# The attention loop of an audio-tower kernel: pipeline depth, engine order, and the tiling of its products

**Profile.** The page is one execution under the profiler, slowest core; times in us unless marked ns, Lnnn a source line. Parts: engine busy times, 40 slices in busy tenths (PEclk is TensorE's granted clock), DMA queues, the critical chain, the costliest instruction groups (busy, mean ns, idle before and its releaser), DMA issues. The chain is left out here.

```text
span 502.7 us, 10802 instructions
## 1 busy us (share of the span) xinstructions
PE 410.0 (82%) x3978; PEld 287.1 (57%) x3978; DVE 366.5 (73%) x803; ACT 242.9 (48%) x395; POOL 212.2 (42%) x160
## 2 busy tenths in 40 slices
PE   8967899999999999857533107998999999999993
PEld 3734677676677766645422003665666758485762
DVE  0856888999889899886788854675767677675641
ACT  1912566655556665422500003947375665849450
POOL 3070334434433343323960053082838374653613
PEclk9555999999999999985555556998999999999998
DMA  8950000000000000000031034062628281726303
GB/s 215 320 168 1 2 12 13 11 21 10 10 10 10 10 10 10 22 12 11 2 112 62 0 99 154 1 191 62 166 88 210 52 245 21 231 35 216 43 3 40
DMA packets 24590, 36.65 MB, mean 73 GB/s; under 512 B 2961, under 2 KB 20626, under 8 KB 23954
## 3 DMA queue, kind: packets, MB, share of 16 engines
q1 hardware_dynamic: 18290, 26.96, 16.2%
q0 software_dynamic: 6144, 8.52, 9.2%
q10 hardware_dynamic: 128, 0.79, 0.8%
HBM read 27.81 MB, written 8.45 MB: 72 GB/s over the span
## 5 line engine op out<-in xcount | busy, mean ns | idle before, releaser
L350 POOL TENSOR_TENSOR ph<-pT,ph 128x1024 f16<-128x1024 f32 x31 | 65.9, 2127 | 121.0 <-ACT pT L1139 90.6
L1278 POOL DMA_INDIRECT out<-parts,token_of x32 | 71.1, 2222 | 85.0 <-DVE parts L1061 82.6
L656 PE MATMUL ring<-kT,wh 128*128 128x512 f16 x384 | 87.5, 387 | 1.4 <-DVE kT L1045 1.4
L1236 ACT ACTIVATE xwin<-ring,b1e 128x512 f16<-128x512 f32 x64 | 44.0, 687 | 61.2 <-PE ring L656 59.9
L1050 DVE TENSOR_TENSOR xwin<-pT,xwin 128x512 f16<-128x512 f32 x64 | 43.9, 691 | 38.7 <-ACT pT L1241 38.6
L656 PEld LDWEIGHTS ring<-kT,wh 128*128 128x128 f16 x384 | 37.6, 99 | 45.8 <-issue 3.2
L1271 POOL DMA_INDIRECT got<-token_rows,token_of x32 | 35.7, 1115 | 46.4 <-issue 46.1
L1241 ACT ACTIVATE pT<-ring,b1e 128x512 f32<-128x512 f32 x64 | 43.5, 679 | 0.0
L675 PE MATMUL ring<-wh,xwin 128*128 128x256 f16 x384 | 43.2, 273 | 0.0
L787 DVE TENSOR_REDUCE negmax<-ring 128x8 f32<-128x1024 f32 x32 | 39.0, 1220 | 1.6 <-PE ring L493 1.6
L675 PEld LDWEIGHTS ring<-wh,xwin 128*128 128x128 f16 x384 | 37.5, 98 | 4.4
(11 more groups left out here) (207 smaller groups left out, 952.5 us busy)
## 6 DMA issues: line engine op xcount, KB each, us to landing
stage<-in_w SPq DMA_DIRECT2D x16, 1024.0 KB, 7.8
stage<-in_wdT SPq DMA_DIRECT2D x3, 1024.0 KB, 12.4
token_rows<-rows SPq DMA_DIRECT2D x1, 2112.0 KB, 7.9
out<-resid SPq DMA_DIRECT2D x16, 128.0 KB, 1.7
b<-in_b SPq DMA_DIRECT2D x1, 1024.0 KB, 6.2
xwin<-in_xwin ACTq DMA_DIRECT2D x2, 384.0 KB, 7.8
got<-token_rows,token_of POOLq DMA_INDIRECT x32, 3.7
out<-parts,token_of POOLq DMA_INDIRECT x32, 4.6
```

The costliest lines, as they stand in the source:

```text
L350: e.tensor_tensor(ph[:, 1, h, :], pT[:, h, :], ph[:, 0, h, :], ALU.subtract).then_inc(p_lo[half], 1)
L656: x = mm(o, W1[p][i][:, k, f * P:(f + 1) * P], gT[j][:, k, :], start=n == 0, stop=n == len(split_terms) - 1)
L1236: sc.activation(hid[0][:, f, :], h1, ACT.Relu, bias=bias, scale=1.0 / WSCALE).then_inc(hid_hi, 1)
L1278: gp.indirect_dma_start(out_rows, bass.IndirectOffsetOnAxis(ap=token_of[:, e, t:t + 1], axis=0), contrib[:, t, :], None, compute_op=ALU.ad ...
```

**Old kernel.**

| what | value |
|---|---|
| time, median of 3 runs | 499.93 us (499.76 to 500.29) |
| time of the profiled execution | 504.46 us |
| its span in the profile | 502.7 us |
| TensorE matmul busy | 410.0 us (82%) |
| VectorE busy | 366.5 us (73%) |
| ScalarE busy | 242.9 us (48%) |
| GpSimd busy | 212.2 us (42%) |
| mean granted TensorE clock | 0.871 of full speed |

**Task.**

```python
def _L0_attn_ref(x, Wq_down, Wk_down, Wv_down, Wq_up_c, Wq_up_e, Wk_up_c, Wk_up_e, Wv_up, Wc):
    ...
    q_lat = (x @ Wq_down).reshape(b, t, H, L)
    ...
    v = jnp.einsum('bthl,ld->bhtd', v_lat, Wv_up)
    cos, sin = _rope_cache(t, DHE)
    q = jnp.concatenate([q_c, _apply_rope(q_e, cos, sin)], axis=-1)
    k = jnp.concatenate([k_c, _apply_rope(k_e, cos, sin)], axis=-1)
    scale = 1.0 / math.sqrt(DH)
    scores = jnp.einsum('bhqd,bhkd->bhqk', q, k) * scale
    causal = jnp.tril(jnp.ones((t, t), dtype=bool))
    scores = jnp.where(causal[None, None], scores, -jnp.inf)
    att = jax.nn.softmax(scores, axis=-1)
    y = jnp.einsum('bhqk,bhkd->bhqd', att, v)
    y = y.transpose(0, 2, 1, 3).reshape(b, t, c)
    return y @ Wc
...
h = _L0_tok_ref(x, ...)
h = h + _L0_attn_ref(_layernorm(h, axis=-1), ...)
h = h + _L0_ffn_ref(_layernorm(h, axis=-1), ...)
```

**Patch.** The loop is deeper: step s of the new loop works on batches from s+3 (first norm) to s-4 (statistics for the second norm), in 22 steps from -3 to 18 on TensorE of which the first and last do part of the work. The order of the work within a step is new on each engine. The rest, by part:

- Heads lie in pairs on rows 0 to 63 and 64 to 127. `kT` is no longer padded with zeros for the other head of the pair; a score product is two products of 64 rows each, into the two banks of a `ring` tile. The product with `pick` is cut in the same way.
- The causal mask of whole blocks of 8 keys comes from 16 columns of `parts` that were zeros (`later_block`, with values of 32768); the rest of it is added in tiles of 32 by 32 on the diagonal.
- The exponentials and the values stay float32, with no high and low parts. The value product has `vv` (32 columns) as the stationary operand; four heads go to the four strips of 32 partitions of `v_ps`. The result lies transposed; it is copied by ScalarE (`yT`) and transposed back (`back`).
- The first norm, and the copy of the high parts of k, go from VectorE to ScalarE; ScalarE copies all of `kT`, VectorE only `qT`.
- Of the loop's work GpSimd keeps none.

```diff
+BLOCK, FAR = 8, 32768.0
+TILE = 32
+def place(h):
+    return h // 8 * 8 + h % 2 * 4 + h % 8 // 2
...
-        kT = [sb(f"kT{i}", [P, HP, 2, P], F16) for i in range(2)]
-        vv = [sb(f"vv{i}", [P, 2, H, DH + 1], F16) for i in range(2)]
+        kT = [sb(f"kT{i}", [P, HP, P], F16) for i in range(2)]
         negmax = sb("negmax", [P, H])
         mst = sb("mst", [P, P], BF16)
         mT = sb("mT", [P, P], BF16)
         pT = sb("pT", [P, H, P])
-        ph = sb("ph", [P, 2, H, P], F16)
-        lift = sb("lift", [P, 1])
+        hot = sb("hot", [P, 2, NB, P], F16)
+        vv = [hot[:, i, 0:NB // 2].rearrange("p b q -> p (b q)").bitcast(F32).rearrange("p (h d) -> p h d", h=H)
+              for i in range(2)]
+        yT = sb("yT", [P, 4, P])
...
-        def low_p(e, b, half):
-            e.wait_ge(p_hi[half], at(b, 1))
-            e.wait_ge(exp_done[half], at(b, 1))
-            h = slice(8 * half, 8 * half + 8)
-            e.tensor_tensor(ph[:, 1, h, :], pT[:, h, :], ph[:, 0, h, :], ALU.subtract).then_inc(p_lo[half], 1)
...
+                pe.wait_ge(q_parts, at(b, 1))
+                pe.wait_ge(k_parts, at(b, 1))
+                pe.wait_ge(xT_lo, upto(b, 3))
+                pe.wait_ge(v_saved, at(b, 1))
                 split = flat(parts[:, :, :])
-                for bank, first in ((front, 0), (qk_ps, HP)):
+                for bank, first in ((tail, 0), (front, HP)):
                     o = bank[:, :].bitcast(F16)
                     for i in range(HP):
                         x = tr(o[:, i * P:(i + 1) * P], split[:, (first + i) * P:(first + i + 1) * P], ident_h[:, :])
                 x.then_inc(qkT_ready, 1)
+            def parity_banks(half):
+                return [ring[half][:, c * 512:(c + 1) * 512] for c in range(2)]
+            def pair_products(left, right, half):
+                for j in range(4):
+                    i = 4 * half + j
+                    for c, o in enumerate(parity_banks(half)):
+                        rows_of = slice(SLOT * c, SLOT * (c + 1))
+                        mm(o[:, j * P:(j + 1) * P], left[rows_of, i, :], right[rows_of, i, :],
+                           start=j == 0, stop=False, skip_group_check=True)
+            def diagonal(left, right, half):
+                for i in range(P // TILE):
+                    t = slice(TILE * i, TILE * (i + 1))
+                    for o in parity_banks(half):
+                        x = mm(o[t, :].rearrange("q (h k) -> q h k", h=4)[:, :, t], left[t, t],
+                               right[t, t].unsqueeze(1).to_broadcast([TILE, 4, TILE]), start=False, stop=True,
+                               skip_group_check=True)
+                return x
             def scores_for_max(b, p, half):
                 pe.wait_ge(exp_done[half], b)
-                pe.wait_ge(kT_even_saved, at(2 * b, half + 1))
-                pe.wait_ge(kT_odd_saved, at(2 * b, half + 1))
+                pe.wait_ge(kT_saved, at(2 * b, half + 1))
                 pe.wait_ge(qT_saved, at(2 * b, half + 1))
-                for c in range(2):
-                    o = ring[half][:, c * 512:(c + 1) * 512]
-                    for j in range(2):
-                        i = 4 * half + 2 * c + j
-                        mm(o[:, j * 2 * P:(j + 1) * 2 * P], qT[p][:, i, :], flat(kT[p][:, i, :, :]),
-                           start=j == 0, stop=False, skip_group_check=True)
-                    x = mm(o.rearrange("q (h k) -> q h k", h=4), ident_bf[:, :],
-                           mask_qk[:, :].unsqueeze(1).to_broadcast([P, 4, P]), start=False, stop=True,
-                           skip_group_check=True)
-                x.then_inc(S_ready[half], 1)
+                pair_products(qT[p], kT[p], half)
+                diagonal(ident_bf, mask_qk, half).then_inc(S_ready[half], 1)
             def max_t(b):
                 pe.wait_ge(mst_ready, at(b, 1))
+                pe.wait_ge(yT_saved, b)
                 tr(mT_ps, mst[:, :], ident_bf[:, :]).then_inc(mT_ready, 1)
             def scores_t(b, p, half):
-                if not half:
-                    pe.wait_ge(mT_saved, at(b, 1))
+                pe.wait_ge(mT_saved, at(b, 1))
                 pe.wait_ge(row_maxed[half], at(b, 1))
-                for c in range(2):
-                    o = ring[half][:, c * 512:(c + 1) * 512]
-                    for j in range(4):
-                        i = 4 * half + 2 * c + j // 2
-                        mm(o[:, j * P:(j + 1) * P], kT[p][:, i, j % 2, :], qT[p][:, i, :],
-                           start=j == 0, stop=False, skip_group_check=True)
-                    for j in range(4):
-                        mm(o[:, j * P:(j + 1) * P], pick[:, 8 * half + 4 * c + j, :], mT[:, :],
+                pair_products(kT[p], qT[p], half)
+                for j in range(4):
+                    for c, o in enumerate(parity_banks(half)):
+                        rows_of = slice(SLOT * c, SLOT * (c + 1))
+                        mm(o[:, j * P:(j + 1) * P], pick[rows_of, 8 * half + 4 * c + j, :], mT[rows_of, :],
                            start=False, stop=False, skip_group_check=True)
-                    x = mm(o.rearrange("q (h k) -> q h k", h=4), ident_bf[:, :],
-                           mask_kq[:, :].unsqueeze(1).to_broadcast([P, 4, P]), start=False, stop=True,
-                           skip_group_check=True)
-                x.then_inc(T_ready[half], 1)
+                diagonal(mask_qk, ident_bf, half).then_inc(T_ready[half], 1)
             def values(b, p, half):
-                pe.wait_ge(p_lo[half], at(b, 1))
-                pe.wait_ge(v_lo, at(b, 1))
-                pe.wait_ge(h2_ready, b)
+                pe.wait_ge(exp_done[half], at(b, 1))
+                if half == 0:
+                    pe.wait_ge(v_saved, at(b, 1))
+                    pe.wait_ge(h2_ready, at(b, -1))
                 for h in range(8 * half, 8 * half + 8):
-                    o = tail[:, 32 * h:32 * h + DH + 1]
-                    mm(o, ph[:, 0, h, :], vv[p][:, 0, h, :], start=True, stop=False)
-                    mm(o, ph[:, 0, h, :], vv[p][:, 1, h, :], start=False, stop=False)
-                    x = mm(o, ph[:, 1, h, :], vv[p][:, 0, h, :], start=False, stop=True)
+                    g, j = divmod(h, 4)
+                    x = mm(v_ps[32 * j:32 * j + 32, g * P:(g + 1) * P], vv[p][:, h, :], pT[:, place(h), :],
+                           start=True, stop=True, skip_group_check=True)
                 x.then_inc(pv_done[half], 1)
+            def back(b):
+                pe.wait_ge(yT_saved, at(b, 1))
+                pe.wait_ge(rope_done, upto(b, 4))
+                if isinstance(b, int):
+                    pe.wait_ge(ynT_saved, b)
+                for g in range(4):
+                    x = tr(qk_ps[:, g * P:(g + 1) * P], yT[:, g, :], ident[:, :])
+                x.then_inc(back_ready, 1)
...
             def out_proj(b):
                 pe.wait_ge(ynT_saved, at(b, 1))
+                pe.wait_ge(mT_saved, upto(b, 3))
+                if isinstance(b, int):
+                    pe.wait_ge(yT_saved, upto(b, 2))
+                    pe.wait_ge(h2_ready, b)
                 for k in range(CT):
-                    x = mm(tail[:, C:2 * C], ynT[:, k, :], wc[:, k, :], start=k == 0, stop=k == CT - 1)
+                    x = mm(v_ps[:, 0:C], ynT[:, k, :], wc[:, k, :], start=k == 0, stop=k == CT - 1)
                 x.then_inc(attn_ready, 1)
...
+            def step(s, p):
+                if runs(s, -1):
+                    scores_for_max(at(s, -1), 1 - p, 1)
+                if runs(s, -2):
+                    values(at(s, -2), p, 0)
+                    values(at(s, -2), p, 1)
+                if runs(s, 1):
+                    qk(at(s, 1), 1 - p)
+                if runs(s, -1):
+                    max_t(at(s, -1))
+                if runs(s, 0):
+                    qk_t(s)
+                if runs(s, -1):
+                    scores_t(at(s, -1), 1 - p, 0)
+                    scores_t(at(s, -1), 1 - p, 1)
+                if runs(s, -2):
+                    back(at(s, -2))
+                if runs(s, -3):
+                    out_proj(at(s, -3))
+                if runs(s, 0):
+                    scores_for_max(s, p, 0)
+                if runs(s, 1):
+                    v(at(s, 1), 1 - p)
+                if runs(s, -2):
+                    yn_t(at(s, -2))
+                if runs(s, 3):
+                    xhat_t(at(s, 3))
+            for s in range(-3, 5):
+                if s == 0:
+                    pe.wait_ge(bf_ready, 1)
+                step(s, s % 2)
+            with pe.Fori(5, NB - 4, 2) as s:
+                step(s, 1)
+                step(s + 1, 0)
+            for s in range(NB - 3, NB + 2):
+                step(s, s % 2)
...
-            def split_qk(b):
-                ve.wait_ge(rope_done, at(b, 1))
-                ve.wait_ge(qkT_ready, b)
-                k = qk[:, H:, :]
```

(228 more changed lines are left out.)

151 lines of the change are left out of this document (46 added, 105 removed).

**Estimate beforehand.** The prediction took the loop to be bound by TensorE, with VectorE close behind: 33 us gained over 16 steps, less 15 for the deeper pipeline, net 18, hence 482 us, between 468 and 500 8 times in 10.

**Outcome.** The kernel now needs 8.0% less time.

The kernel after takes 460.77 us (median of 4 runs, 459.84 to 462.34) against 500.11 us before: a ratio of 0.9197, 95% interval 0.9165 to 0.923, or 39.3 us less.

A forecast was written before the change was run, and what follows sets the result against it.

The forecast's parts named there:

- Small tiles run together: TensorE in the loop: 64-row products 1.32 us instead of 2.64, mask tiles 0.44 instead of 1.76, value products 1.0 instead of 4.0.
- The value products in four strips: TensorE in a loop step: sixteen float32 value products take 1.0 us if the four strips run together, otherwise 4.0.
- The diagonal mask as eight tiles of 32 by 32: TensorE in a loop step: the 32 mask tiles take 0.44 us four at a time, or 1.76 one after the other.
- The strongest way to end slower: Loop: small tiles run one after the other, TensorE needs 13.7 us a step, 548 us in all; chance of slower 0.17.
- Shortening both engines: Loop: only shortening TensorE (10.42 us busy in an 11.00 us window) and VectorE (9.94) together shortens a step.
- TensorE busy 8.1 us a step: Loop: TensorE's busy time falls from 10.42 to about 8.1 us a step, summed from products removed and added.
- The score passes: TensorE in a loop step: both passes with their mask tiles fall from 4.4 us to 1.8.
- A step of 9.0 us: Loop: three engines near 8 us plus waits give 9.0 us a step, 2.05 less; 16 steps give 33 us.
- 15 us lost in filling and draining a deeper loop: Loop's start and end: five more filling and draining steps at about 3 us each give back 15 us.
- What leaves GpSimd is worth nothing by itself: Loop: taking work off GpSimd alone gains nothing, since only shortening TensorE and VectorE shortens a step.

**Why the prediction was right in its main mechanism and wrong in its size.**

The main cause: the attention loop is bound by TensorE before and after, and a step of it fell from 11.06 to 8.56 us on the mean, 37.6 us over 15 steps in the profiles (the medians of the whole kernel differ by 39.3). A step got shorter in two ways. TensorE's small tiles run together, and TensorE no longer waits for the row maxima. VectorE had to be relieved in the same change: with its work put back, TensorE waits for it.

- **Small tiles run together: assumed, and right.** Score products of 64 rows in the two row halves take 0.23 us for eight; with all of them put into one half it was 0.46 us, and the kernel took 481.83 us, some 19 more. The value products in four strips take 1.01 us, where 1.0 was forecast; issued strip by strip they took 2.39, and the kernel 477.55 us. The diagonal mask as eight tiles of 32 by 32 takes 0.23 us, twice the 0.11 that 0.44 us for four such groups comes to; as whole products it took 0.45, and the kernel 473.34 us. The strongest way to end slower, tiles one after the other, did not come about. (Its sum was also too high: 13.7 us a step is 2.65 above 11.05 and not about 3, which gives some 542 us in place of 548.)
- **Shortening both engines: right.** With the VectorE work that the change removed put back as idle operations the kernel took 486.9 us, 26 more, and TensorE waited 1.08 us for the maxima in a step.
- **TensorE busy 8.1 us a step: too low.** It was busy all of a step, 8.7 to 8.9 us in the middle of the loop. The score passes measured 2.7 us (0.33 + 0.23 + 0.32 + 0.24 in the first, 1.56 in the second) where 1.8 was forecast. The sum had nothing for a change of tile shape. A group of eight 64-row products takes 0.23 us where products of the same shape follow, and 0.33 where the 32 by 32 tiles follow; two whole mask products took 0.45 us before products of their own shape, and 0.54 before products of 64 rows. The score passes change the shape eight times a step, into and out of the mask tiles; at about 0.10 us each that is an estimate of 0.8 of the missing 0.9 us. The Trainium skill, "TensorEngine Tiling (Array Packing)", Tiling Modes, says that changing the tiling mode drains the engine; the 0.10 us here agrees.
- **A step of 9.0 us: near, in part by luck.** Waits of 0.9 us were added to 8.1 us of work. The work was 0.6 us more, and in the middle of the loop there were no waits: TensorE was busy 10.00 us of a 10.00 us window. The two misses partly cancel. Over the loop this term is 37.6 us where 33 was forecast.
- **15 us lost in filling and draining a deeper loop: the step that failed.** Five more steps had been counted at about 3 us each. From the first norm to the first maxima the kernel before took 17.12 us and the kernel after 15.87; from the last maxima to the router 13.04 and 11.24. Together 3.05 us less, where 15 more were forecast. The 15 us that were not lost are most of the 21 us by which the forecast of 482 us missed. The 3.05 us can't all be put down to the change: filling ran at a granted clock of 0.50 up to 48 us before, and up to 36 us after. In the kernel before with a short GpSimd pass, where the clock rose for part of the filling, it took 16.16 us. Why the deeper loop cost nothing here was not tried by a run and stays open. The likeliest reading, argued from the trace: filling lasts as long as the first batch's chain from norm to maxima, and draining as long as the last batch's chain from maxima to the router; the depth changes what other batches do meanwhile, and not the length of these chains.
- **"What leaves GpSimd is worth nothing by itself": wrong.** GpSimd's subtraction of 2.12 us overlapped VectorE's cast of the maxima, which took 0.68 us where 0.17 is its time alone, and TensorE waited 0.52 us for it in each step. With GpSimd's pass cut to a quarter in the kernel before, the cast took 0.17 us, the wait went, a step took 10.58 us in place of 11.08, and the kernel took 491.39 us against 500.62. It was to be seen in the trace of before: a cast of 16 columns that takes as long as one of 1,024.

How much of the gain is due to the depth of the loop and the order of the operations, apart from the tiles and the relief, was not tried by itself; that TensorE has no wait left in the middle of the loop is all that the trace says of it.

**What to carry to other kernels.**

When a loop is bound by one engine, don't price a deeper pipeline by a number of extra steps: here five more cost nothing that could be measured. Ask first whether the chain of the first or of the last batch gets longer. Add a price for each change of tile shape to a sum of small products. Look for operations whose duration doesn't fit their shape: the one that takes four times its own cost may be waiting for something, and an engine that seems to cost nothing may be what it waits for. Small tiles on TensorE pay in full only if the engine next in line is relieved in the same change: with VectorE's work put back, about a third of the gain was left.

**What the runs showed of the hardware that was not expected.**

- A VectorE cast of 128x16 float32 to bfloat16 in SBUF, begun while a GpSimd subtraction ran, ended 0.04 us after that ended: 0.68 us in place of 0.17. The Trainium skill, "SBUF — State Buffer", Who interferes with whom, says that casts can need the ports that VectorE shares with GpSimd, and that the later of the two waits until the first has finished; this trace agrees. The row maximum that VectorE took from PSUM during the same pass was not longer: 1.21 us, and 1.22 with GpSimd's pass short.
- Two row halves run together even when four products of one half are issued before the four of the other: 0.23 us for eight in either order, 461.9 us for the kernel against 460.77. For the strips of 32 columns the order does matter: 1.01 us going round the four strips, 2.39 us with four in the same strip in a row. Why these differ was not tried.
- A change of tile shape costs TensorE about 0.10 us: eight 64-row products take 0.23 us before products of the same shape and 0.33 before 32 by 32 tiles, and two 128x512 products 0.45 and 0.54 us before products of the same and of another shape.
